# Moving the stores of a normalised 2-D DCT kernel from SyncE to GpSimd, with single-group transfers and a packed statistics chain

### Which function is being tuned?

```python
def dct_filter(n):
    v = jnp.arange(n, dtype=jnp.float32)[:, None]
    j = jnp.arange(n, dtype=jnp.float32)[None, :]
    f = jnp.cos(jnp.pi * (0.5 + j) * v / n) / jnp.sqrt(jnp.float32(n))
    return f * jnp.where(v != 0, jnp.sqrt(jnp.float32(2.0)), jnp.float32(1.0))

def conv(x):                        # x: (16, 256, 128, 128)
    y = jnp.einsum('bchw,vw->bchv', x, dct_filter(128))
    return jnp.einsum('bchv,kh->bckv', y, dct_filter(128))

def gn(v, G=32, eps=1e-5):
    g = v.reshape(B, G, C // G, H, W)
    m = jnp.mean(g, axis=(2, 3, 4), keepdims=True)
    s = jnp.var(g, axis=(2, 3, 4), keepdims=True)
    return ((g - m) / jnp.sqrt(s + eps)).reshape(v.shape)

out = x + conv(gn(x))
```

### Which lines change?

- Every load and every store now moves one group (512 KB), with a semaphore for each slot of the ring.
- SyncE only loads. How far ahead it loads follows from how far the statistics have come (plus four groups), where before it was the ring's length alone.
- GpSimd issues the stores: in its step for group g it waits for the residual of group g-3 and issues that store; the last ones follow its loop.
- The statistics' batches are smaller at the end (four of 4 groups), their chain is packed into fewer steps, and it starts 7 steps ahead of its groups, or 4 where the batch has no split input.
- Stage 1 of the last 16 groups is float32 throughout (14 of them were split before).

```diff
...
@@ -53,6 +52,7 @@
 
 STAGE2_LAG = 2
 X_SPLIT_LEAD = 3
+STORE_LAG = 3
 
 T_GAIN = 64.0
 D_GAIN = 64.0
@@ -64,7 +64,7 @@
     "FFFFFFFFFFPFPFPF"
     "FPFPFPPFPFPFPPFP"
     "FPFPPFPFPFPPFPFP"
-    "FPPPFPPPFPPPPPPP"
+    "FFFFFFFFFFFFFFFF"
 )
 STAGE2 = (
     "FFPPPFFPFFPPPPPP"
@@ -77,10 +77,11 @@
 WARM_UP = 8
 
 
-SIZES = (4, 4) + (8,) * 7
+SIZES = (4, 4, 8, 8, 8, 8, 8, 4, 4, 4, 4)
 STARTS = tuple(sum(SIZES[:m]) for m in range(len(SIZES)))
-CHAIN_AHEAD = 10
 FIRST_CHAINS = (-4, 0, 4, 9)
+CHAIN_AHEAD = 7
+CHAIN_AHEAD_UNSPLIT = 4
 FIRST_STEP = -4
 
 CHAIN = 10
@@ -91,27 +92,25 @@
 END = 99
 FIRST_PLACES = ((0, 99), (1, 0), (1, 0), (1, 0), (1, 0), (1, 0), (1, 0), (1, 5), (1, 5), (2, 0))
 EARLY_PLACES = ((0, 99), (1, 1), (1, 1), (1, 2), (1, 3), (1, 3), (1, 4), (2, 1), (2, 2), (2, 5))
-LATER_PLACES = ((0, 99), (2, 1), (2, 1), (2, 2), (2, 2), (2, 99), (2, 99), (4, 1), (4, 2), (6, 1))
+LATER_PLACES = ((0, 99), (1, 1), (1, 1), (1, 2), (1, 2), (1, 3), (1, 3), (2, 1), (2, 2), (3, 1))
 
 
 FIRST_TOTALS = {
     (0, 0): (2, 0), (0, 1): (2, 0), (1, 0): (3, 1), (1, 1): (4, 0), (2, 0): (6, 1), (2, 1): (7, 0),
     (3, 0): (11, 0), (3, 1): (12, 1),
 }
-TOTAL_PLACES = (2, 4)
+TOTAL_PLACES = (1, 2)
 FIRST_ROOTS = ((2, 0), (4, 0), (6, 1), (12, 1))
-ROOT_PLACE = 6
+ROOT_PLACE = 3
 FIRST_RATES = (0, 4, 8, 13)
-RATES_PLACE = 7
+RATES_PLACE = 5
 
 
 BY_SCALAR = {9: ((2, 1), (3, 0)), 12: ((4, 0), (6, 0))}
 
-STATS_LEAD = 18
-FIRST_STATS = {
-    -4: 4, -3: 6, -2: 10, -1: 10, 0: 10, 1: 10, 2: 14, 3: 15, 4: 16, 5: 16, 6: 19, 7: 23, 8: 24, 9: 24,
-    10: 27, 11: 27, 12: 31, 13: 32, 14: 32,
-}
+FIRST_STATS = {-4: 4, -3: 6, -2: 10, -1: 10, 0: 10, 1: 10, 2: 14, 3: 15, 4: 16, 5: 16, 6: 19, 7: 23, 8: 24, 9: 24}
+
+LOAD_MARGIN = 4
 
 
 def dct_rows(n):
@@ -122,21 +121,36 @@
     return (f * np.where(v != 0, np.sqrt(np.float32(2.0)), np.float32(1.0))).astype(np.float32)
 
 
-def stats_until(step, groups):
+def chain_first(m):
+
+    if m < len(FIRST_CHAINS):
+        return FIRST_CHAINS[m]
+    unsplit = set(STAGE1[STARTS[m]:STARTS[m] + SIZES[m]]) == {FULL}
+    return STARTS[m] - (CHAIN_AHEAD_UNSPLIT if unsplit else CHAIN_AHEAD)
+
+
+def stats_until(step):
 
     if step < FIRST_STEP:
         return 0
-    return min(FIRST_STATS.get(step, step + STATS_LEAD), groups)
+    if step in FIRST_STATS:
+        return FIRST_STATS[step]
+    for m in range(len(FIRST_CHAINS), len(SIZES)):
+        if step <= chain_first(m):
+            ahead = chain_first(m) - step
+            steps = chain_first(m) - chain_first(m - 1)
+            return STARTS[m] + SIZES[m] - SIZES[m] * ahead // steps
+    return sum(SIZES)
 
 
 def build(nc, x, dct_t, out):
     groups = x.shape[0] * x.shape[1] // IMAGES
     assert groups == sum(SIZES) == len(STAGE1) == len(STAGE2)
     assert all(STAGE2[g] != FULL or STAGE1[g] == FULL for g in range(groups))
-    assert groups % PAIR == RING % PAIR == SINGLE_LOADS % PAIR == 0
+    assert groups % PAIR == RING % PAIR == 0
     batch_of = [m for m in range(len(SIZES)) for _ in range(SIZES[m])]
-    pairs_in = x.rearrange("b (q c) h w -> (b q) h c w", c=PAIR * IMAGES)
-    pairs_out = out.rearrange("b (q c) h w -> (b q) h c w", c=PAIR * IMAGES)
+    groups_in = x.rearrange("b (q c) h w -> (b q) h c w", c=IMAGES)
+    groups_out = out.rearrange("b (q c) h w -> (b q) h c w", c=IMAGES)
     dc_of_ones = float(dct_rows(P)[0].astype(np.float64).sum() ** 2)
 
     def rank(plan, kinds, g):
@@ -198,10 +212,9 @@
         mean_squared_ps = totals_ps[:, 2 * groups:2 * groups + max(SIZES)]
         deviation_ps = totals_ps[:, 3 * groups:3 * groups + max(SIZES) * PARTS]
 
-        first_loaded = [sem(f"first_loaded{i}") for i in range(SINGLE_LOADS)]
         first_half_loaded = sem("first_half_loaded")
-        loaded = [sem(f"loaded{i}") for i in range(RING // PAIR)]
-        stored = [sem(f"stored{i}") for i in range(RING // PAIR)]
+        loaded = [sem(f"loaded{i}") for i in range(RING)]
+        stored = [sem(f"stored{i}") for i in range(RING)]
         dct_loaded = sem("dct_loaded")
         dct_halves = sem("dct_halves")
         ones_done = sem("ones_done")
...
@@ -308,65 +315,32 @@
 
         @block.sync
         def _(sp):
-            def load(g):
-                s = g % RING // PAIR
+            def load_part(g, first, images, signal):
                 if inside(g - RING):
 
-                    sp.wait_ge(stored[s], g // RING * 16)
+                    sp.wait_ge(stored[g % RING], g // RING * 16)
                 sp.dma_start(
-                    x_ring[:, s * PAIR:(s + 1) * PAIR, :].rearrange("p g (i w) -> p (g i) w", w=P),
-                    pairs_in[g // PAIR],
-                ).then_inc(loaded[s], 16)
-
-            def load_part(g, first, images, signal):
-                i = g % PAIR * IMAGES + first
-                sp.dma_start(
-                    x_ring[:, g, first * P:(first + images) * P].rearrange("p (i w) -> p i w", w=P),
-                    pairs_in[g // PAIR][:, i:i + images, :],
+                    x_ring[:, g % RING, first * P:(first + images) * P].rearrange("p (i w) -> p i w", w=P),
+                    groups_in[g][:, first:first + images, :],
                 ).then_inc(signal, 16)
 
-            def store(g):
-                s = g % RING // PAIR
-
-                sp.wait_ge(added, g + 1)
-                sp.dma_start(
-                    pairs_out[g // PAIR],
-                    x_ring[:, s * PAIR:(s + 1) * PAIR, :].rearrange("p g (i w) -> p (g i) w", w=P),
-                ).then_inc(stored[s], 16)
-
-            def store_part(g, first, images):
-                s, i = g % RING // PAIR, g % PAIR * IMAGES + first
-                if first + images < IMAGES:
-
-                    sp.wait_ge(added_first_half, 1)
-                else:
-
-                    sp.wait_ge(added, g + 1)
-                sp.dma_start(
-                    pairs_out[g // PAIR][:, i:i + images, :],
-                    x_ring[:, g % RING, first * P:(first + images) * P].rearrange("p (i w) -> p i w", w=P),
-                ).then_inc(stored[s], 16)
+            def loads_until(g):
+
+                return min(stats_until(g + STAGE2_LAG + 1) + LOAD_MARGIN, g + RING - 1, groups)
 
             sp.dma_start(dct[:, :], dct_t).then_inc(dct_loaded, 16)
             load_part(0, 0, IMAGES // 2, first_half_loaded)
-            load_part(0, IMAGES // 2, IMAGES // 2, first_loaded[0])
-            for g in range(1, SINGLE_LOADS):
-                load_part(g, 0, IMAGES, first_loaded[g])
-            for g in range(SINGLE_LOADS, RING, PAIR):
-                load(g)
-            for g in range(PAIR - 1, groups - PAIR, PAIR):
-                store(g)
-
-                following = g + 1 - 2 * PAIR + RING
-                if RING <= following < groups:
-                    load(following)
-            store_part(groups - 2, 0, IMAGES)
-            store_part(groups - 1, 0, IMAGES // 2)
-            store_part(groups - 1, IMAGES // 2, IMAGES // 2)
-
-            for s in range(RING // PAIR):
-                stores = len(range(s, groups // PAIR, RING // PAIR))
-                sp.wait_ge(stored[s], (stores + (2 if s == (groups // PAIR - 1) % (RING // PAIR) else 0)) * 16)
+            load_part(0, IMAGES // 2, IMAGES // 2, loaded[0])
+            for g in range(1, loads_until(0)):
+                load_part(g, 0, IMAGES, loaded[g])
+            for g in range(groups - 1):
+
+                sp.wait_ge(added, g + 1)
+                for following in range(loads_until(g), loads_until(g + 1)):
+                    load_part(following, 0, IMAGES, loaded[following % RING])
+            for s in range(RING):
+                stores = len(range(s, groups, RING))
+                sp.wait_ge(stored[s], (stores + (1 if s == (groups - 1) % RING else 0)) * 16)
 
         @block.vector
         def _(dve):
...
@@ -674,6 +648,18 @@
                 nc.gpsimd.tensor_scalar(part_stats[:, g, :, 1 + which], row[:, g:g + 1].broadcast_to([P, PARTS]),
                                         gain, None, ALU.mult).then_inc(rows_kept, 1)
 
+            def store_part(g, first, images):
+                if first + images < IMAGES:
+
+                    pool.wait_ge(added_first_half, 1)
+                else:
+
+                    pool.wait_ge(added, g + 1)
+                pool.dma_start(
+                    groups_out[g][:, first:first + images, :],
+                    x_ring[:, g % RING, first * P:(first + images) * P].rearrange("p (i w) -> p i w", w=P),
+                ).then_inc(stored[g % RING], 16)
+
             nc.gpsimd.memset(ones[:, :], 1.0).then_inc(ones_done, 1)
             for g in range(groups):
                 for place in range(2):
@@ -685,10 +671,16 @@
                             rates(m, k)
                 if g % PAIR == PAIR - 1:
                     take_mean_off(g)
+                if inside(g - STORE_LAG):
+                    store_part(g - STORE_LAG, 0, IMAGES)
                 if STAGE2[g] == BY_POOL:
                     low_of_t(g)
```

(10 more changed lines are left out.)

### What does the profiler show before the change?

How to read it: one execution, slowest core, us unless ns; L and a number is a source line. 1 busy time by engine, 2 the same in 40 slices (tenths; PEclk the granted TensorE clock), 3 DMA queues, 4 the chain that set the end, 5 groups by cost and what they waited for, 6 DMA issues and landing times.

```text
span 258.9 us, 7040 instructions; the slowest of 8 cores (252.8 to 258.9 us)
## 1 busy us (share of the span) xinstructions
PE 212.0 (82%) x2836; PEld 206.9 (80%) x2836; DVE 199.8 (77%) x335; ACT 183.2 (71%) x277; POOL 157.0 (61%) x169
## 2 busy tenths in 40 slices
PE   6648885999950989996989969869999999798970
PEld 6548884999950989896989869769999999797860
DVE  1548759999733879987988897689999987775890
ACT  3204782676990289985998879958899999899610
POOL 0002651276995066894879777767789777969500
PEclk9858799999996599997999999979999999999995
DMA  5999899999999999999999999999999967454588
GB/s 156 232 254 273 230 257 252 281 284 276 176 296 305 306 300 295 287 300 273 321 292 267 320 304 302 297 311 306 298 309 335 276 182 204 137 172 137 168 238 237
DMA packets 86272, 67.62 MB, mean 261 GB/s; under 512 B 1120, under 2 KB 70880, under 8 KB 86240
## 3 DMA queue, kind: packets, MB, share of 16 engines
q1 hardware_dynamic: 86240, 67.18, 93.2%
HBM read 33.62 MB, written 33.55 MB: 259 GB/s over the span
## 4 chain that ended last, share of the span: by engine, by line
DMA 34%; DVE 16%; ACT 13%; PE 13%; issue 10%; SPq 8%; POOL 2%; DVEq 0%; ACTq 0%; POOLq 0%
DMA x_ring<-x_dram 22%; DMA out_dram<-x_ring 12%; DVE x_ring L475 6%; DVE part_stats L377 6%; SPq L316 6%; ACT th L546 5%; PE t_ps L717 4%; ACT xh L559 3%; ACT x_full L565 3%; DVE tl L452 2%; SPq L323 2%; PE y_ps L696 2%; PE y_ps L698 2%; PE y_ps L697 2%; ACT t_full L548 2%
## 5 line engine op out<-in xcount | busy, mean ns | idle before, releaser
L377 DVE BATCH_NORM_STATS2 part_stats<-x_ring 128x6 f32<-128x512 f32 x124 | 79.0, 680 | 30.5 <-DMA x_ring<-x_dram 30.5
L696 PE MATMUL y_ps<-dh,th 128*128 128x128 f16 x464 | 83.6, 223 | 11.8 <-DVE x_ring L475 10.3
L698 PE MATMUL y_ps<-dh,tl 128*128 128x128 f16 x464 | 83.6, 223 | 0.0
L697 PE MATMUL y_ps<-dl,th 128*128 128x128 f16 x464 | 83.6, 223 | 0.0
L630 POOL TENSOR_TENSOR xl<-x_full,xh 128x1024 f16<-128x1024 f32 x34 | 72.5, 2133 | 18.3 <-ACT x_full L565 18.3
L623 POOL TENSOR_TENSOR tl<-t_full,th 128x1024 f16<-128x1024 f32 x31 | 66.1, 2134 | 23.6 <-ACT t_full L548 23.6
L475 DVE SCALAR_TENSOR_TENSOR x_ring<-y_ps,undo,x_ring 128x1024 f32<-128x1024 f32 (+1 forms) x59 | 73.7, 1254 | 6.9 <-PE y_ps L698 6.4
L717 PE MATMUL t_ps<-dct,x_ring 128*128 128x128 f32 x480 | 67.2, 294 | 13.3 <-DVE tl L452 9.1
L717 PEld LDWEIGHTS t_ps<-dct,x_ring 128*128 128x128 f32 x480 | 61.5, 205 | 15.0 <-issue 11.2
L696 PEld LDWEIGHTS y_ps<-dh,th 128*128 128x128 f16 x464 | 47.5, 102 | 12.2 <-issue 10.6
L546 ACT ACTIVATE th<-t_ps,inverse 128x512 f16<-128x512 f32 x48 | 32.9, 692 | 28.2 <-PE t_ps L717 25.6
(11 more groups left out here) (48 smaller groups left out, 177.4 us busy)
## 6 DMA issues: line engine op xcount, KB each, us to landing
out_dram<-x_ring SPq DMA_DIRECT2D x31, 1024.0 KB, 9.9
x_ring<-x_dram SPq DMA_DIRECT2D x3, 512.0 KB, 8.8
x_ring<-x_dram SPq DMA_DIRECT2D x2, 256.0 KB, 4.0
out_dram<-x_ring SPq DMA_DIRECT2D x1, 512.0 KB, 5.8
out_dram<-x_ring SPq DMA_DIRECT2D x2, 256.0 KB, 5.2
x_ring<-x_dram SPq DMA_DIRECT2D x30, 0.5 KB, 11.2
dct<-dct_dram SPq DMA_DIRECT2D x1, 64.0 KB, 2.1
```

What stands on the lines that cost most here:

```text
L377: nc.vector.bn_stats(into[:, bank, :], x_ring[:, g % RING, bank * BANK:(bank + 1) * BANK]).then_inc(bn_done, 1)
L696: nc.tensor.matmul(into, high, dh[:, :], start=first, stop=False, skip_group_check=True)
L697: nc.tensor.matmul(into, high, dl[:, :], start=False, stop=False, skip_group_check=True)
L698: return nc.tensor.matmul(into, low, dh[:, :], start=False, stop=True, skip_group_check=True)
```

### What were the times without the change?

| what | value |
|---|---|
| time, median of 3 runs | 261.14 us (259.47 to 262.09) |
| profiled execution: its own time | 261.31 us |
| its span, slowest core (of 252.8 to 258.9 us) | 258.9 us |
| granted TensorE clock of that core | 0.93 of full speed |
| busy: PE, DVE, ACT, POOL | 212.0, 199.8, 183.2, 157.0 us |
| moved over the span | 67.62 MB, mean 261 GB/s |

### Faster or slower?

Change in run time: +12.6%.

The changed kernel took 295.02 us (291.65 to 296.68, four runs) against 260.72 us before (259.47 to 262.09): ratio 1.126, 95% interval 1.116 to 1.136, slower by 34 us. The profiled execution's own time is 294.52 us, its span 292.6 us. In some executions the cores of one die have a lower granted clock than the others and take longer: a ratio with an interval leaves those out, and one without an interval compares the medians of all executions.

What follows compares the result with a forecast made beforehand. Transfers were taken to bind until the loads end, then TensorE and ScalarE. A shorter end gave about 247 us with free store issues; 18 us for GpSimd's issues made 265 us, range 246 to 284.

Steps and rivals of the forecast that it cites:

- the shorter end: After the last load: 14 groups left instead of 26, giving a span of 244 us for 259.
- With store issues that cost nothing, 247 us.: Whole kernel: last load issued at 203 us, 14 groups in 34 us, last store some 7 later; time about 247 us.
- 1.0 us for eight f32 products.: TensorE's stage 1 in the last groups: 1.0 us a group, beside 1.4 us for 24 f16 products; 14 groups 34 us.
- relief for ScalarE and GpSimd: Last 16 groups: GpSimd and ScalarE lose 14 input splits, 2.13 us each on GpSimd.
- GpSimd's issues cost 1 to 2 us each, 13 to 45 us in all.: Groups 16 to 47: with stores GpSimd needs 3.9 to 4.9 us a group against 3.5; 18 us added.

### Why was the prediction wrong?

The prediction said 265 us, 246 to 284: the shorter end would save 14 us and GpSimd's issues would cost about 18. The kernel took 295.02 us. That the time would grow came right in part by luck: with the measured price of the issues, 11 us, the same sum gives 258 us, faster than the 260.72 before.

**The main cause, not in the prediction at all.** The kernel is slower by 34 us (260.72 to 295.02, ratio 1.126) mainly because the plan of the statistics was changed: they are measured less far ahead of their groups (18 groups before, 15 now, and 8 near the end), and their chain is packed into fewer steps, starts later and has smaller batches at the end. The prediction used this plan only to find when the last load goes out, and put its price at nothing without a reason. With the plan of before put back, and the stores by GpSimd, the f32 end and the single-group transfers as changed, the kernel took 276.96 us, a ratio of 1.049 (1.036 to 1.062), and 275.59 us, a ratio of 1.051, in a second kernel whose plan is the same but for four early steps. So the plan is worth 7 to 8%, more than half of the loss. Most of it lies in the last 22 of the 64 groups: from the residual of group 41 to the last one it is 64 to 65 us before on the eight cores, 82 to 85 in the changed kernel, and 69 on most cores (67 to 74) with the plan put back.

The plan has two parts. With only the statistics measured 18 groups ahead again, and the loads with them, the kernel took 287.28 us (281.5 to 290.01), 1.096, and those 22 groups 73 us: 3 to 5% of the time comes with the late statistics. By what path they cost it is not shown. The rest, some 3%, comes with the packed chain, its start 7 or 4 steps ahead instead of 10, and the batches of 4, which were not told apart. For this part the waits show a path. Each batch's chain crosses twice from VectorE to TensorE, for a sum over partitions that stands in TensorE's program between the products of two groups. The kernel before placed the first such sum two steps after the chain's start and the second two steps later; packed, they come one step after the start and one step later. TensorE gets there before VectorE has the sum, waits 0.65 us and 1.30 us in one chain at 239 and 245 us, and starts the stage 2 behind it late. TensorE stands 22.1 us at the sums in the changed kernel, 9.5 us before, 7.6 and 9.2 us in the two kernels with the plan put back. The waits are not the measure of the loss: with the early statistics alone they were still 22.2 us, and with the stores back on SyncE 25.6. VectorE's idle time before the residual, for the stage 2 that it needs, went from 6.4 to 38.1 us, but GpSimd's issues put alone into the kernel before raise it to 22.7 already. That the sums' waits make up this part of the loss is argued, not shown.

**"With store issues that cost nothing, 247 us."** This step failed. With the store issues back on SyncE the kernel took 284.93 us. The step put the end of the kernel 14 groups behind the last load: that load at 203 us, the groups at 34 us. The last load went out at 230.7 us. The transfers did not set that time: by the new rule this load waits for the residual of group 48, which ended at 209.4 us before the change and, being 21 us late, at 230.6 us after it. Nor does the last load set the end. With the loads let run as far as the ring allows, the last one went out at 190.3 us, and the ratio was 1.114 (1.107 to 1.122), which overlaps the 1.126 (1.116 to 1.136) of the changed kernel. Fewer groups left at the last load is no gain when the loads do not bound the groups behind it. And from the last load's issue to the start of the last residual it took 53 us, not 34.

**"1.0 us for eight f32 products."** This term was mis-sized by two. The row read was 2.00 us for 16 products, taken for two groups of eight. But 30 groups with f32 stage 1 gave 480 records, and 43 gave 688: 16 to a group of 8 images, two for each image. So stage 1 of a group costs TensorE 2.00 us against 24 x 0.056 = 1.3 us for the split one, both at full clock, and 2.37 against 1.57 us at the granted clock of 0.81. In the sum the 14 groups would have had 48 us, not 34, which alone takes the forecast from 265 to 279 us. The f32 end, counted as relief for ScalarE and GpSimd, was a load on the engine that bounds there: put into the kernel before, it filled TensorE for 40 us of 40, and that kernel took 0.6% to 1.7% more; splitting the end again in the changed kernel brought the ratio to 1.102, where the chains of the last batches also start earlier. Two counts were off by one: 13 subtractions are saved at the end, not 14, and 36, not 37, stand in groups 16 to 47.

**"GpSimd's issues cost 1 to 2 us each, 13 to 45 us in all."** The mechanism was right, the size just below the low edge. An issue of one 512 KB store holds GpSimd for 0.905 us, 58.8 us for 65. GpSimd had 13.5 us free of 60 between 100 and 160 us before (46.55 busy). With only the stores moved to GpSimd, one group each, it was busy 58.35 of 60 and the kernel took 274.29 us, ratio 1.043 (1.039 to 1.048): 11 us, against the 18 in the sum. The Trainium skill, "Perfetto Trace Analysis", section "DMA Instruction — SWDGE (GPSIMD)", says that this recorded time is the writing of descriptors on GpSimd's own cores and not the transfer. The trace agrees that it is not the transfer: 0.905 us on the engine, 7.6 us (median) from issue to landing.

The estimates, each by its own run: the plan of the statistics 7 to 8%, GpSimd as issuer 4%, the f32 end about 2%. They add up to about the 12.6%. They are not independent (the f32 end sets when the last chains start), and the single-group loads were not tried alone.

The granted clock is no main cause. In the changed kernel's profiled execution one core of the slower-clocked kind (mean 0.836) took 290.8 us and one at 0.944 took 287.2 us, both some 30 us over the kernel before; in another execution all eight cores had 0.92 to 0.95, and it still took 291.65 us.

### What carries over to other kernels?

How far ahead small statistics are measured, and how many steps of slack each of their hand-overs between two engines has, can be worth more than the issuing of the stores: here that plan cost 7 to 8%, and 65 stores issued by a busy engine 4%. When a rule derives one distance from others, work out its values step by step before you read an experiment on it: here the rule for late statistics gave the early ones of before as soon as the chain and the batches were put back. Before you give GpSimd the issues, multiply their time by their number and compare it with its idle time in the stretch where it is busiest, not over the span. And before you price a product from a row, divide the count of records by the number of operations in the source.

### What did the runs show of the hardware?

- A 512 KB store of 128 partitions x 8 pieces of 512 bytes, issued by GpSimd, held it for 0.90 us (median; 0.75 to 1.11), the same where the DMA share was 1.00 and where it was 0.68; SyncE's issue of a load lasted 0.37 to 4.44 us (median 1.74).
- One float32 product of 128 x 128 by 128 x 128 gives two records on TensorE and takes 0.125 us per record at full clock (2.00 us for 16).
- Within one execution the granted clock of the cores differed: in the stretch of 240 to 260 us cores 0, 1, 6 and 7 had 0.81, core 2 had 0.91, cores 3, 4 and 5 had 0.99 to 1.00, and the spans were within 6 us.
